# Free placement of score and weigh products, gate exponential as a power on GpSimd, and a new order table

**Profiler page.** How to read it: one execution, slowest core, us unless ns; L and a number is a source line. 1 busy time by engine, 2 the same in 40 slices (tenths; PEclk the granted TensorE clock), 3 DMA queues, 4 the chain that set the end, 5 groups by cost and what they waited for, 6 DMA issues and landing times.

```text
span 368.7 us, 8510 instructions; the slowest of 8 cores (359.9 to 368.7 us)
## 1 busy us (share of the span) xinstructions
PE 326.9 (89%) x2864; PEld 296.5 (80%) x2864; DVE 239.9 (65%) x981; ACT 213.9 (58%) x703; POOL 119.9 (33%) x130
## 2 busy tenths in 40 slices
PE   0277689999899999999899999999988898999994
PEld 0266679898897879889789999988877887888994
DVE  1576586776756597576678754857466768866444
ACT  2345276674667277566736984666469547954400
POOL 2043222431335133432422533522333643262022
PEclk9999989999999999999999999999999999998579
DMA  7967765556310124231011132140000000000000
GB/s 178 262 197 190 229 204 167 161 169 186 93 59 1 59 87 146 86 116 59 1 60 57 62 113 59 58 144 2 0 3 0 2 3 3 28 2 1 30 0 28
DMA packets 20055, 30.45 MB, mean 83 GB/s; under 512 B 2230, under 2 KB 9910, under 8 KB 20014
## 3 DMA queue, kind: packets, MB, share of 16 engines
q1 hardware_dynamic: 20014, 29.93, 26.9%
HBM read 19.96 MB, written 9.96 MB: 81 GB/s over the span
## 4 chain that ended last, share of the span: by engine, by line
PE 63%; issue 8%; ACT 8%; DVE 7%; DMA 5%; POOL 5%; SPq 3%; POOLq 0%; DVEq 0%
PE ps_f L544 10%; PE ps_f L545 9%; PE ps_f L546 9%; PE ps_t L747 7%; PE ps_s L732 7%; PE ps_mo L589 6%; ACT prob L871 4%; PE ps_av L770 3%; POOL prob L1285 3%; DMA vx<-in_wk 3%; PE ps_mo L575 3%; DMA bias<-bias_scratch 2%; PE ps_av L776 2%; PE ps_f L630 2%; PE ps_s L575 2%
## 5 line engine op out<-in xcount | busy, mean ns | idle before, releaser
L871 ACT ACTIVATE prob<-prob,low 128x128 f32<-128x128 f32 x256 | 99.9, 392 | 66.6 <-DVE low L1185 66.4
L1285 POOL TENSOR_TENSOR prob<-prob,inv 128x512 f32<-128x512 f32 x64 | 67.3, 1052 | 161.6 <-DVE inv L1194 161.4
L1205 DVE COPY prob_t<-ps_t 128x512 f32<-128x512 f32 x64 | 43.9, 686 | 26.4 <-PE ps_t L747 26.2
L871 ACT ACTIVATION_READ_ACCUMULATOR prob<-prob,low 128x1 f32 x256 | 47.9, 187 | 0.0
L747 PE MATMUL ps_t<-const,prob 128*128 128x128 f32 x256 | 40.6, 281 | 5.2 <-POOL prob L1285 4.7
L1185 DVE CUSTOM_DVE_ANT_0 prob<-ps_s,bias 128x128 f32<-128x128 f32 x128 | 29.5, 286 | 15.4 <-PE ps_s L732 10.3
L747 PEld LDWEIGHTS ps_t<-const,prob 128*128 128x128 f32 x256 | 28.0, 140 | 13.0 <-POOL prob L1285 9.5
L1185 DVE CUSTOM_DVE_ANT_0 prob<-ps_s,const 128x128 f32<-128x128 f32 x128 | 29.3, 284 | 4.5 <-PE ps_s L732 4.3
L589 PE MATMUL ps_mo<-wp_s,at 128*128 128x256 f32 x128 | 29.4, 382 | 0.0
L630 PE MATMUL ps_f<-toep,r_st 120*128 120x256 f32 x64 | 14.5, 323 | 13.6 <-DVE r_st L990 9.7
L589 PEld LDWEIGHTS ps_mo<-wp_s,at 128*128 128x128 f32 x128 | 23.7, 190 | 3.4
(11 more groups left out here) (183 smaller groups left out, 932.7 us busy)
## 6 DMA issues: line engine op xcount, KB each, us to landing
bias_scratch<-c_s SPq DMA_DIRECT2D x32, 256.0 KB, 2.1
bias<-bias_scratch SPq DMA_DIRECT2D x32, 256.0 KB, 3.5
raw<-in_x_t SPq DMA_DIRECT2D x4, 256.0 KB, 4.7
at<-in_wv SPq DMA_DIRECT2D x2, 512.0 KB, 8.0
raw<-in_ctx_t SPq DMA_DIRECT2D x4, 256.0 KB, 3.4
wp_s<-in_wproj SPq DMA_DIRECT2D x1, 1024.0 KB, 9.3
x<-in_wfc_t SPq DMA_DIRECT2D x4, 256.0 KB, 4.4
xn<-in_x SPq DMA_DIRECT2D x4, 256.0 KB, 3.4
```

Of the source, the lines that this page charges most:

```text
L871: nc.scalar.activation(p[:, h * T:(h + 1) * T], p[:, h * T:(h + 1) * T], ACT.Exp, bias=low[k % 2][:, h:h + 1], scale=-1.0, accum_out=total ...
L1205: nc.vector.tensor_copy(prob_t[k % 2][:, :], TP[:, :]).then_inc(prob_out[kind], 1)
L1285: nc.gpsimd.tensor_tensor(p, p, inv[k % 2][:, :].unsqueeze(2).to_broadcast([P, 4, T]), ALU.mult).then_inc(normed[kind], 1)
```

**Old kernel.**

- time, 3 runs: 373.77 us median (368.72, 373.77, 386.15)
- profiled execution: 370.52 us, span of its slowest core 368.7 us
- spans of the cores: 359.9 to 368.7 us
- granted clock, mean by core: 0.968 to 0.989
- PE busy: 326.9 us (89%)
- DVE busy: 239.9 us (65%)
- ACT busy: 213.9 us (58%)
- POOL busy: 119.9 us (33%)

**Task.**

```python
# self-attention: 16 heads of width 64, causal, with a relative bias
logits = Q @ K.T / 8 + mask + einsum('bhtn,ntp->bhtp', X @ Wr + br, D)   # n = 10
x = layernorm(x + softmax(logits) @ V @ Wproj + bproj)
# cross-attention: 16 heads of width 16, causal
x = layernorm(x + concat(softmax(q @ k.T / 4) @ v) @ Wo.T)
# mixture of 8 experts, top 2
vals, idx = top_k(x @ w_gate.T, 2); weights = softmax(vals)
y = sum_e gate[t, e] * (gelu(x @ w_fc[e].T) @ w_proj[e])
out = layernorm(x + y)
```

**Change tried.** The score and second products become words of the table, `SCORE` and `WEIGH`, which may stand anywhere in the first or second part of a step, or in the third, behind the transposes. The exponential of the gate, `GX`, goes from ACT to POOL, as a power of e. In the item `FC`, ACT's waits change their order. Nearly every item has a new place. Before, `R/0@0` came after `SPLIT/4@0` and before `C/0@0`; now it comes ahead of `SPLIT/1@0`. `Q/0@0` moves from step -2 to step -4. `WO/1@3`, the last output projection of the cross-attention, moves from step 66 to 67. No item is added and none removed.

```diff
-    -7: ("SPLIT/0@0 XS@0", "", "CONST@0 SPLIT/1@0 SPLIT/2@0 RS/0@0 SPLIT/3@0"),
-    -6: ("SPLIT/4@0", "", "R/0@0"),
-    -5: ("R/1@0", "C/0@0", "C/1@0 XS@1"),
-    -4: ("K/0@0", "", "SPLIT/5@0"),
-    -3: ("", "K/1@0", "RS/1@0"),
-    -2: ("C/2@0 SPLIT/6@0 Q/0@0", "", "R/2@0 C/3@0"),
-    -1: ("V/0@0 RS/2@0", "", "R/3@0 C/4@0 Q/1@0 RS/3@0"),
-    0: ("", "", "R/0@1 C/5@0 K/2@0 RS/0@1"),
-    1: ("", "C/6@0", "C/7@0 V/1@0 SPLIT/7@0"),
+    -7: ("SPLIT/0@0 XS@0 CONST@0 R/0@0", "", ""),
+    -6: ("RS/0@0 SPLIT/1@0", "SPLIT/2@0 SPLIT/3@0", ""),
+    -5: ("", "", "C/0@0 SPLIT/4@0 R/1@0"),
+    -4: ("Q/0@0 C/1@0 R/2@0", "", "RS/1@0 RS/2@0 SPLIT/5@0"),
+    -3: ("K/0@0 C/2@0", "", "R/3@0"),
+    -2: ("C/3@0", "", ""),
+    -1: ("SCORE", "XS@1 C/4@0 Q/1@0", "SPLIT/6@0 K/1@0"),
+    0: ("Q/2@0 V/0@0", "R/0@1", "RS/3@0 C/5@0 RS/0@1 Q/3@0 LDX@0"),
+    1: ("SCORE R/1@1", "C/6@0", "SPLIT/7@0 K/2@0"),
...
-    59: ("ST@1", "RT@2 FC/0@2 LN3@1", "GX@2"),
-    60: ("FC/1@2 GA@2 GATE@2 FC/2@2", "", ""),
+    59: ("", "SCORE RT@2", ""),
+    60: ("FC/0@2 LN3@1", "GA@2 GATE@2 FC/1@2 WEIGH", "FC/2@2"),
...
-    65: ("X2T/0@3", "", ""),
-    66: ("WO/1@3 WOT/1@3", "X2L/0@3 MO/3@2 ST@2 RT/0@3", "LN2/1@3 GA/0@3 GATE/0@3 GX/0@3 FC/0@3 MON@2 X2L/1@3"),
-    67: ("", "MOT@2 X2T/1@3", "FC/1@3 FC/2@3 GT/0@3 GX/1@3 RT/1@3 GB/0@3 FC/3@3 GA/1@3 GATE/1@3 LN3@2 GB/1@3 FC/4@3"),
+    65: ("WOT/1@3", "", ""),
+    66: ("", "GX/0@3", ""),
+    67: (
+        "WO/1@3 RT/0@3 FC/0@3 GX/1@3 LN2/1@3 MON@2 MO/3@2",
+        "X2T/1@3 FC/1@3 GA/0@3 FC/2@3 GATE/0@3 X2L/1@3 RT/1@3 GT/0@3 FC/3@3 ST/0@3 GA/1@3 GATE/1@3",
+        "FC/4@3 GB/0@3",
+    ),
...
@@ tensor
+            def place(it, t):
+                if it[0] == "SCORE":
+                    score_pair(t + 1)
+                elif it[0] == "WEIGH":
+                    weigh_pair(t - 2)
+                else:
+                    item(it)
             for t in range(FIRST, END):
                 first, second, third = table.get(t, ([], [], []))
-                for it in first:
-                    item(it)
-                if t % 2:
-                    score_pair(t + 1)
-                else:
-                    weigh_pair(t - 2)
-                for it in second:
-                    item(it)
+                for it in first + second:
+                    place(it, t)
                 turn(t)
                 for it in third:
-                    item(it)
+                    place(it, t)
@@ scalar
-                elif what == "GX":
-                    a, b = seqs(it)[0], seqs(it)[-1] + 1
-                    act.wait_ge(tops_ready, g + n + 1)
-                    nc.scalar.activation(gsc[:, 2 + a:2 + b], gsc[:, a:b], ACT.Exp).then_inc(gexp_ready, 1)
                 elif what == "FC":
-                    act.wait_ge(pe["FC"], 4 * g + n + 1)
                     if n == 0 and g < NG - 1:
                         act.wait_ge(pe["WP"], sum(u[0] == "WP" for u in mob_users[:mob_users.index(("MO", 0, g))]))
                         need(act, h_lo, 4 * g)
                     elif n == 0:
                         act.wait_ge(summed["A"], 4 * NG)
+                    act.wait_ge(pe["FC"], 4 * g + n + 1)
                     nc.scalar.activation(hidden_of(it), packed(F, it), ACT.Gelu).then_inc(ev["FC"], 1)
...
                     for it in first:
-                        item(it)
-                    av(t - 2)
+                        place(it, t)       # av(t - 2) where the word is WEIGH
                 for it in second + third:
-                    item(it)
+                    place(it, t)
@@ gpsimd
+            nc.gpsimd.memset(euler[:, :], EULER).then_inc(euler_set, 1)
+            pool.wait_ge(euler_set, 1)
...
+                elif what == "GX":
+                    a, b = seqs(it)[0], seqs(it)[-1] + 1
+                    pool.wait_ge(tops_ready, g + n + 1)
+                    nc.gpsimd.tensor_tensor(gsc[:, 2 + a:2 + b], euler[:, a:b], gsc[:, a:b], ALU.pow).then_inc(gexp_ready, 1)
```

More of the change, by code:

```diff
@@ L26 @@
 HALF = 8
+EULER = 2.718281828459045
 BY_SEQUENCE = ("WO", "WON", "WOT", "LN2", "X2T", "X2L", "RT", "GX", "GA", "GATE", "GT", "FC", "GB", "HG", "MO",
@@ L51 @@
 STEPS = {
-    -7: ("SPLIT/0@0 XS@0", "", "CONST@0 SPLIT/1@0 SPLIT/2@0 RS/0@0 SPLIT/3@0"),
-    -6: ("SPLIT/4@0", "", "R/0@0"),
-    -5: ("R/1@0", "C/0@0", "C/1@0 XS@1"),
-    -4: ("K/0@0", "", "SPLIT/5@0"),
-    -3: ("", "K/1@0", "RS/1@0"),
-    -2: ("C/2@0 SPLIT/6@0 Q/0@0", "", "R/2@0 C/3@0"),
-    -1: ("V/0@0 RS/2@0", "", "R/3@0 C/4@0 Q/1@0 RS/3@0"),
-    0: ("", "", "R/0@1 C/5@0 K/2@0 RS/0@1"),
-    1: ("", "C/6@0", "C/7@0 V/1@0 SPLIT/7@0"),
-    2: ("C/0@1", "C/1@1 Q/2@0", "SPLIT/8@0 RS/1@1 R/1@1"),
@@ L120 @@
[L120 to L123, removed]
-    65: ("X2T/0@3", "", ""),
-    66: ("WO/1@3 WOT/1@3", "X2L/0@3 MO/3@2 ST@2 RT/0@3", "LN2/1@3 GA/0@3 GATE/0@3 GX/0@3 FC/0@3 MON@2 X2L/1@3"),
-    67: ("", "MOT@2 X2T/1@3", "FC/1@3 FC/2@3 GT/0@3 GX/1@3 RT/1@3 GB/0@3 FC/3@3 GA/1@3 GATE/1@3 LN3@2 GB/1@3 FC/4@3"),
-    68: (
[L128 to L131, removed]
[59 rows of a table added]
@@ new lines @@
+    52: ("WEIGH", "", ""),
+    53: ("", "SCORE HG/0@1 KX@3", "FC/3@1"),
+    54: ("GB/2@1 HG/1@1 QX@3", "HG/2@1", "GB/3@1 MO/0@1 WEIGH"),
+    55: ("SCORE", "HG/3@1 MO/1@1", ""),
+    56: ("", "MO/2@1 WEIGH MON@1", "WON@2 MO/3@1 WOT@2 WO@2"),
+    57: ("", "LN2@2 SCORE VX@3", ""),
+    58: ("X2T@2 MOT@1", "WEIGH", "X2L@2 GX@2"),
+    59: ("", "SCORE RT@2", ""),
+    60: ("FC/0@2 LN3@1", "GA@2 GATE@2 FC/1@2 WEIGH", "FC/2@2"),
+    61: ("GT@2", "SCORE GB/0@2 ST@1 HG/0@2", "WO/0@3 GB/1@2"),
+    62: ("HG/1@2 ST@2 FC/3@2", "WEIGH WON/0@3", "GB/2@2"),
@@ new lines @@
+    63: ("", "MO/0@2 WOT/0@3 HG/2@2 GB/3@2", "MO/1@2"),
+    64: ("LN2/0@3 HG/3@2 X2L/0@3", "WON/1@3", "WEIGH X2T/0@3 MO/2@2"),
+    65: ("WOT/1@3", "", ""),
[5 more added lines that the diff above has]
+    ),
+    68: (
+        "HG/0@3 GB/1@3 GB/2@3 HG/1@3 FC/5@3 GT/1@3 HG/2@3 MOT@2 MO/0@3 GB/3@3 FC/6@3 GB/4@3 LN3@2 GB/5@3 "
+        "MO/1@3 HG/3@3 HG/4@3 HG/5@3 GB/6@3",
+        "MON/0@3",
+        "HG/6@3 FC/7@3 MOT/0@3 GB/7@3 MO/2@3 HG/7@3 MON/1@3 MO/3@3 MO/4@3 MOT/1@3 MO/5@3 MO/6@3 LN3/0@3 "
+        "LN3/1@3 ST/1@3 MO/7@3",
@@ L144, in items @@
     def items(text):
-        return [(w.split("@")[0].split("/")[0], int((w.split("@")[0] + "/0").split("/")[1]), int(w.split("@")[1]))
+        return [(w.split("@")[0].split("/")[0], int((w.split("@")[0] + "/0").split("/")[1]), int((w + "@0").split("@")[1]))
                 for w in text.split()]
@@ L276, in decoder_kernel @@
         gsc = sb("gsc", 8)
+        euler = sb("euler", 2)
         gate_1, gate_2 = sb("gate_1", 2 * NE), sb("gate_2", 2 * NE)
@@ L326, in decoder_kernel @@
         w_hi, w_lo, w_lo_pool = sem("w_hi"), sem("w_lo"), sem("w_lo_pool")
+        euler_set = sem("euler_set")
         const_pool, const_dve = sem("const_pool"), sem("const_dve")
@@ L894, in av, with place @@
                     nc.scalar.activation(dst, AV[r:r + 64, 0:2 * T].rearrange("p (c t) -> p c t", c=2), ACT.Copy).then_inc(av_out["B"], 1)
+            def place(it, t):
+                if it[0] == "WEIGH":
+                    av(t - 2)
+                else:
+                    item(it)
             for t in range(FIRST, END):
```

**Predicted.** PE was taken to bound the kernel through most of the span. Savings of 2 + 3 + 0.5 = 5.5 us from the profiled 370.5 us gave 365 us, put at 366.5 us because the earlier median lay 3 us higher; range 357 to 372 us.

**After the run.** Faster: a run takes 5.0% less time than it did.

The changed kernel takes 352.41 us (median of 4 runs, 352.12 to 353.13). Its ratio to the kernel before is 0.9496, with a 95% interval of 0.9383 to 0.9608. The profiled execution took 352.27 us, with spans of 345.1 to 350.5 us (359.9 to 368.7 before).

A forecast was written before the change was run, and what follows sets the result against it.

The forecast's parts named there:

- a sum of 5.5 us: Whole kernel: 2 us in the middle, 3 us at the start and 0.5 us from the gate exponential, off the profiled 370.5 us.
- A new order there can win only some 2 us over the whole middle: Middle, PE busy 48.47 of 50 us between 100 and 150 us: no matmul removed, only PE's idle few per cent winnable.
- The half clock near the end: I count nothing: Near the end, clock 0.50 for 15 us: full clock would save 7 us; counted as nothing, but widens the range.
- the gap that the prediction took as the cause: Near the end: a gap in PE's work ahead of the half clock, said to stay in the new tail; no size given.
- The start: First 30 us: R/0 evicted ahead of the weight splits, so the bias pieces start earlier; worth 3 us.
- The gate exponential: ACT drops three table loads, 3.8 us in all, for a POOL power of 0.673 us; about 0.5 us reaches the end.
- The strongest way to a slower result: Later WO/1 and displaced pieces stall an engine, DMA absorbs the start's saving, half clock lasts 8 us longer: net 378 us.

**Why the prediction had the direction right and the size wrong.**

The prediction said 366.5 us, in a range of 357 to 372 us, and gave faster by over 2% a chance of 0.40. Measured were 352.4 us, below that range: a gain of some 17 us against 369.1 to 370.5 us before, where a sum of 5.5 us was forecast. The likeliest outcome named, within 2% of the kernel before (0.52), was not the one that came. The sum had also mixed two starting points: 5.5 us off the profiled 370.5 us is 365 us, off the median of 373.8 us it is 368 us, and 366.5 us lies between.

**Main cause of the result.** Nearly all of the gain comes from the new table, that is from the order of the work on in-order engines and the free places of scores and second products, in three stretches. In the attention slots (289.5 to 282.5 us, mean of the cores) TensorE is idle 9.9 us instead of 14.6 us. Behind the last slot (the tail, 37.6 to 32.1 us) its clock no longer falls to half before the last 2 us. Ahead of the first slot (37.8 to 33.2 us) one eviction no longer waits for a weight load. With the old order put back at the start alone the kernel took 358.1 us, with it in the tail alone 362.8 us, and with scores and second products at fixed places in the new order 366.9 us, against 352.4 us. No run put the old order back in the slots alone, and none changed the order of ScalarE's waits in `FC` alone.

**"A new order there can win only some 2 us over the whole middle": this step failed: the term was read too small.** It was read from a window in which TensorE was busy 48.47 of 50 us. But that is 1.5 us of idle time in 50, and over 289.5 us the kernel before had 14.6 us of it. The slots became 7.0 us shorter, 4.7 us by less idle time; in the changed kernel the same window is busy 49.83 us. The other 2.3 us are less busy time, though 1.8 us more of it went to a lower clock. About 1 us of work (an estimate: 8 of some 2,510 matmuls, 0.11 to 0.21 us apart) left the slots for the start and the tail. The rest is open; short stalls inside what the profile counts as busy are likely but not shown.

The idle time of the kernel before had no single cause: the largest parts were the transposes waiting for GpSimd's scaling (3.8 us) and a bias product waiting for VectorE (2.5 us). One place that changed is `FC/0` of group 1. In the kernel before (core 7) ScalarE stood still there for 6.9 us and then, at 270.08 us, began with its table load, just after the last product of the output projection `WP/1` of group 3 (266.39 + 3.62 = 270.01 us). In the changed kernel (core 0) ScalarE still waits for that product, but for 0.8 us, and the table load runs ahead of that wait. The places of the items and the new order of the waits in `FC` can both have done this, and no run tells them apart. In the eight slots around it (49 to 56) the idle time of TensorE fell from 3.2 to 1.4 us.

The free places are what makes the new order work: with fixed ones the slots took 296.1 us, longer than the 289.5 us of the old order, also at fixed places. This isn't the worth of free places for the old order, which was never run with other places; it shows that order and places are one choice. With the nine second products that stood behind the transposes moved ahead of them, the kernel took 352.36 us, so that place gave nothing.

**"The half clock near the end: I count nothing": this step failed too.** The prediction priced full clock at 7 us and held that the new tail keeps the gap ahead of the fall. The tail became 5.5 us shorter, its clock loss (length times what the granted clock lacks to 1) falling from 6.1 to 0.8 us and its idle time by only 0.8 us. With the old order in the tail alone, the loss was 9.0 us and the tail 40.5 us; with the new order there but scores and second products at fixed places, the tail stayed at 32.0 us.

What TensorE did ahead of the fall can be read in the kernel before, core 7 (timeline):

```profile
337.38 0.41 PE L637 MATMUL ps_f<-const,x 128*128 128x128 f32 x2 [0.43 <-DVE x L963]
...
338.16 0.27 PE L546 MATMUL ps_f<-x_t_hi,wfc_s_lo 128*128 128x128 f32 x1
338.27 0.28 PE L544 MATMUL ps_f<-x_t_hi,wfc_s_hi 128*128 128x128 f32 x1
...
338.78 0.41 PE L544 MATMUL ps_f<-x_t_hi,wfc_s_hi 128*128 128x128 f32 x1
338.99 0.41 PE L545 MATMUL ps_f<-x_t_lo,wfc_s_hi 128*128 128x128 f32 x1
```

The starts go from 0.11 us apart to 0.21 us apart, in the middle of dense work, about one microsecond after a wait of 0.43 us for VectorE. In the 5 us ahead of that (333.4 to 338.4 us) TensorE had been busy 4.47 us; the gap that the prediction took as the cause is no larger than this. The new tail has the 12 matmuls of 256 columns of MO/3 of group 2 between the first two blocks of 128 columns, and waits less there (0.3 us on core 0, in one wait, between 310 and 350 us). But core 1 of the kernel before ran the old order, was busy 4.57 and 4.56 us in the windows from 335 and 340 us, and kept its full clock. So the order makes the fall likely (in the tail: 7 of 8 cores with the old kernel, 8 of 8 with the old tail alone, none with the new one before its last 2 us), and what tips a single core stays open. That the new tail has a full clock was not foreseen, and no run shows which item of it does it.

The new order has a short fall of its own earlier, ahead of the last slot, on six of the eight cores: on core 0 the granted clock is 0.66 from 300 to 305 us. The kernel before has one near 277 us on two cores. The clock loss of the slots rose from 2.2 to 4.0 us.

The Trainium skill, page "TensorE: Matmul & The Clock Gate", section "What's actually happening", says that the default state is throttled and activity releases the throttle. The traces agree as to the two levels, 1.00 and 0.50 of full speed (2.4 and 1.2 GHz). On core 7 of the kernel before they show the fall after 5 us with the engine 89% busy, and half clock for 15 us with it 99% busy.

**The start: right mechanism, term somewhat small.** It was forecast that the eviction of R/0 ahead of the weight splits starts the bias pieces earlier, worth 3 us. The first slot came 4.6 us earlier, and with R/0 alone put back behind the splits it came at 38.0 us again and the kernel took 357.3 us. The bias read and the loads of the weights didn't absorb it.

**The gate exponential: right that little of it counts.** 0.5 us was forecast, from three table loads less on ScalarE. The power on GpSimd took 0.632 us (0.673 us assumed). With the exponential back on ScalarE the kernel took 352.5 us: the difference of 0.1 us is within the spread. That kernel has four loads more than the changed one, not three: one of them, in its tail, is the load back for the gelu of `FC` at 332.05 us, 0.02 us after an exponential. ScalarE's busy time fell from 213.9 to 199.9 us, but with the exponential back on it, it is 205.6 us: the larger part came from the new order, which has six loads fewer.

The Trainium skill, page "ScalarE: Activation LUTs", section "What ACT_TABLE_LOAD costs", gives about 1.283 us for a load and 1.38 us for a drain with it. The traces agree on the load, 1283 ns each time. They show no idle time around it that would be the drain: in the tail of the kernel with the exponential on ScalarE a load starts at 326.72 us, 0.02 us after the instruction before ends (326.50 + 0.20), and the next activation runs at 328.01 us.

The strongest way to a slower result, a stall from the later WO/1 of the last group and a longer stretch of half clock, didn't come.

**What to carry to other kernels.**

A busy share of 97% in one window does not make the gain of a new order small: scale its idle time to the whole stretch, and look at which waits stand behind it. Where engines walk one table in order, place the item that waits for a late producer (here a second product, a copy of the transposes) behind as much ready work as there is, and put nothing that only waits for a load ahead of a short link of the chain. Count a stretch of half clock as time that a new order can win, also where the engine is 99% busy in it, as it was here.

**What the runs showed of the hardware that was not expected.**

At the start TensorE ran at half its later rate while the granted clock of that window read 1.00. In the changed kernel, core 2:

```profile
16.95 0.41 PE L554 MATMUL ps_f<-xt_lo,wq_s_hi 128*128 128x256 f32 x1
17.16 0.36 PE L555 MATMUL ps_f<-xt_hi,wq_s_lo 128*128 128x256 f32 x1
17.36 0.28 PE L553 MATMUL ps_f<-xt_hi,wq_s_hi 128*128 128x256 f32 x1
17.48 0.28 PE L554 MATMUL ps_f<-xt_lo,wq_s_hi 128*128 128x256 f32 x1
```

Matmuls of 256 columns start 0.21 us apart up to 17.2 us, then 0.12 us apart. In the kernel before, the same core changed its pace at 22.1 us. So part of an earlier start is an earlier full rate, which the clock row doesn't show; the spacing of equal matmuls does.
